# Dense layers of six chunks cut into 32-column strips and run inside the per-sample product units

## The chip, the cores and the metric

One core of a Trainium2 chip runs the whole kernel. The metric is the device time in microseconds (us) of one execution.

## The reference, cut to what matters

```python
e = stack([tbl_k[ids[:, k]] for k in range(26)], axis=1)        # (2048, 26, 128)
all_emb = concatenate([bottom[:, None, :], e], axis=1)          # (2048, 27, 128)
gram = einsum('bfd,bgd->bfg', all_emb, all_emb)                 # 27 x 27 per sample
z = gram[:, TRIU_I, TRIU_J]                                     # 351 pairs per sample
h = concatenate([z, bottom], axis=1)                            # 479 wide
h = maximum(h @ W_top1 + b_top1, 0)                             # 512
h = maximum(h @ W_top2 + b_top2, 0)                             # 256
y = h @ W_top3                                                  # (2048, 1)
```

Everything is float32. Each sample gathers one row of 128 numbers from each of 26 tables, takes all pairwise dot products of its 27 vectors, and runs them through three dense layers (the "tower").

## The kernel before, in words

**Tiles and chunks.** The batch is 16 tiles of 128 samples. Two neighbouring tiles make a chunk (chunks 0 to 6 hold tiles 0 to 13); tiles 14 and 15 are chunks 7 and 8 by themselves. A tower layer works on a chunk, that is on 256 columns (128 for the last two chunks).

**The embedding rows** of a tile come in two ways. Sixteen tables are read by row gathers: GpSimd issues one indirect DMA of 128 rows per table and tile (L361), four to a group, into a ring of ten slots of four (`ROWS_RING`). A group waits only until the group ten places ahead of it has been transposed. TensorE transposes a group, four 128x128 matmuls, in a step called "turn" (L604), and ScalarE copies the result to `embT` (`copy_turn`, L502). Ten small tables are kept on chip and looked up by one-hot matmuls, a step called "pick" (L588, L589, 16 or 20 matmuls of up to 512 columns for several tiles at once). VectorE makes the one-hot operands (L432) and ScalarE copies the result to `hotT` (L494). Tiles 0, 1, 14 and 15 gather 20 tables, the others 16. ScalarE's `stage(t)` copies the looked-up features and the bottom vector (`botT`) of tile t into `embT` (L518, L520). It starts once the products of tile t-1 are done, and waits first for the semaphore `bottom_in` of its chunk. Turns and picks write three PSUM banks in turn (`featP`), so a step waits until the third step before it has been copied.

**The per-sample products** ("gram" steps, L621) are one 128x32 by 128x27 matmul per sample. Sample number `32 q + g` of a tile uses strip q of the array: weights in array columns 32q to 32q+31 and output in PSUM partitions 32q to 32q+31. A tile has two units (u = 0, 1) of 64 matmuls, sixteen for each strip. A float32 matmul is two instructions in the trace (two passes), so a unit shows 128, a layer step of 8 matmuls shows 16. A unit with u = 0 also waits for the copy of its tile's last turn and for `stage`.

**The tower.** "hidden1" (c, y) is half of the first layer of chunk c: two output blocks of four full 128x128 matmuls (L638 with the bottom vectors, L642 with the pairs in `zT`). "hidden2" is the second layer, two output blocks of four matmuls (L657). "y" is the third layer, sixteen passes of 64 columns in four strips (L670), the four passes of one strip ahead of those of the next. Gram, hidden1, hidden2 and y steps share three PSUM banks in turn (`workP`, `WORK`). ScalarE copies out gram u = 0, hidden1 y = 0 and the result; VectorE copies out gram u = 1, hidden1 y = 1 and hidden2 (`ON_ACT`, `ON_DVE`).

**Regrouping.** After the products of a chunk's last tile, SyncE writes the products to DRAM in four DMAs (`write_products`, L278), waits for them, waits until hidden1 of the chunk before has read `zT`, and reads the pairs back in three DMAs (`read_pairs`, L287). For the last chunk half of this is on ScalarE's queue. SyncE also reloads `botT` for chunk c+2 as soon as hidden1 (c, 1) is done (L296).

**The order** is one written-out list, `STEPS`; every engine walks through it in that order and waits on semaphores. In the list below, T is a turn, P a pick, G a gram unit, H1, H2, Y tower steps, written with tile or chunk and part. Tiles 3 to 5 and the end read:

```
T3.0 P16 T3.1 H1(0,1) T3.2 T3.3 P17 G3.0 H2(0) G3.1
Y0 T4.0 P18 T4.1 P19 T4.2 T4.3 G4.0 H1(1,0) G4.1
T5.0 P20 T5.1 H1(1,1) T5.2 T5.3 P21 H2(1) G5.0 P22 G5.1
...
T13.0 P40 T13.1 H1(5,1) T13.2 T13.3 P41 P42 G13.0 P43 G13.1
T14.0 T14.1 H2(5) T14.2 T14.3 T14.4 G14.0 Y5 G14.1
T15.0 T15.1 T15.2 H1(6,0) T15.3 T15.4 G15.0 H1(6,1) G15.1
H2(6) H1(7,0) Y6 H1(7,1) H2(7) Y7 H1(8,0) H1(8,1) H2(8) Y8
```

Of the kernel before, what the change touches and what calls it, by code (L numbers as in the profile page):

```python
# [5 lines left out]
P = 128  # L6
# [5 lines left out]
H1, H2 = 512, 256  # L12
# [91 lines left out]
def dlrm_tower(nc, bottom, ids, hot_ids, tables, w1, b1, w2, b2, w3, scratch, out):  # L104
# [7 lines left out]
    with ExitStack() as ctx:  # L112
# [75 lines left out]
        def tower_steps(t):  # L188

            steps = []  # L190
            for c, tiles in enumerate(CHUNKS[:LAST - 2]):
                if t == tiles[-1] + 1:
                    steps += [("hidden1", c, 0)]
                if t == tiles[-1] + 2:
                    steps += [("hidden1", c, 1)] + ([("hidden2", c, 0), ("y", c, 0)] if c < LAST - 3 else [])
            return steps
# [6 lines left out]

        def window(t):

            picks = [x for x in picks_from(t + 1) if t != 1 or x not in picks_from(2)[:2]]
            tower = tower_steps(t)
            late = [x for x in tower if x[0] == "y"]
            tower = [x for x in tower if x[0] != "y"]
            steps = []  # L210
            if t % 2 == 0:
                steps = picks + tower
            else:
                while picks or tower:
                    steps += picks[:1] + tower[:1]
                    picks, tower = picks[1:], tower[1:]
            steps, middle = steps[:-1], steps[-1:]
            rows = turns(t)
            mixed = []
            while len(rows) > 2:  # L220
                mixed += rows[:1] + steps[:1]
                rows, steps = rows[1:], steps[1:]
            return mixed + rows + steps + [("gram", t, 0)] + middle + [("gram", t, 1)] + late
# [10 lines left out]
        def last_windows():  # L234

            c = LAST - 3
            rows = turns(NT - 2)
            steps = rows[:2] + [("hidden2", c, 0)] + rows[2:] + [("gram", NT - 2, 0), ("y", c, 0), ("gram", NT - 2, 1)]
            rows = turns(NT - 1)
            steps += rows[:3] + [("hidden1", c + 1, 0)] + rows[3:]  # L240
            steps += [("gram", NT - 1, 0), ("hidden1", c + 1, 1), ("gram", NT - 1, 1)]
# [310 lines left out]
        def _(pe):  # L552
# [73 lines left out]
            def hidden1(c, y):  # L626

                step = ("hidden1", c, y)
                n = len(CHUNKS[c]) * P
                half, cols = part(c)  # L630
                wait_work_free(step)
                if y == 0:
                    pe.wait_ge(weights_in, 16 * 5)
                    pe.wait_ge(bottom_in[half], 16 * ((c - (c == LAST)) // 2 + 1))
                for k in range(2):
                    col = slice((2 * y + k) * P, (2 * y + k + 1) * P)
                    acc = workP[:, work_at(step), k * CN:k * CN + n]
                    nc.tensor.matmul(acc, w1_sb[:, 3, col], botT[:, half, cols], start=True, stop=False)  # L638
                    if y == k == 0:
                        pe.wait_ge(z_in[c % 2], 16 * 3 * (c // 2 + 1))  # L640
                    for kt in range(3):
                        last = nc.tensor.matmul(acc, w1_sb[0:K, kt, col], zT[0:K, kt, cols],  # L642
                                                start=False, stop=kt == 2)
                        if k == 1 and kt == 2:
                            last.then_inc(work_full, 1)

            def hidden2(c):

                step = ("hidden2", c, 0)
                n = len(CHUNKS[c]) * P  # L650
                wait_work_free(step)
                wait_work_copied(pe, ("hidden1", c, 0))
                wait_work_copied(pe, ("hidden1", c, 1))
                for o in range(H2 // P):
                    acc = workP[:, work_at(step), o * CN:o * CN + n]
                    for k in range(H1 // P):
                        last = nc.tensor.matmul(acc, w2_sb[:, k, o * P:(o + 1) * P], h1T[:, k, 0:n],  # L657
                                                start=k == 0, stop=k == H1 // P - 1)
                        if o == H2 // P - 1 and k == H1 // P - 1:
                            last.then_inc(work_full, 1)  # L660
# [16 lines left out]
            for step in STEPS:  # L677
# [7 lines left out]
                elif kind == "hidden1":  # L685
                    hidden1(x, y)
                elif kind == "hidden2":
                    hidden2(x)
                else:
                    result(x)  # L690

# [40 lines left out]
```

## Time and profile before

| what | value |
|---|---|
| median of 3 runs | 386.55 us (383.94 to 390.65) |
| span of the profiled execution, first to last instruction | 382.8 us |
| TensorE matmul busy | 344.8 us (90%) |
| GpSimd busy | 260.8 us (68%), in 280 instructions |
| VectorE, ScalarE busy | 225.6 us (59%), 133.2 us (35%) |
| granted TensorE clock, mean | 0.994 |

The profiled execution's own time is not among the three runs; its span is 3.75 us below their median, and the profile counts nothing outside first and last instruction. A busy TensorE is not an engine at its peak: its matmuls overlap, each row's duration includes some 0.2 us of latency, and what a step costs is the distance from its first start to the next step's first start.

### The profile page before, as it was taken

Reading aid. Unit: us, or ns where it says so; the run is one execution under the profiler, and the core shown is the slowest. Engines: PE = TensorE matmul, PEld = TensorE weight load, DVE = VectorE, ACT = ScalarE, POOL = GpSimd, SP = SyncE. Lnnn points to the kernel's source line nnn. Section 1 sums busy time; section 2 is a strip of 40 time slices with the busy share of each in tenths; the row PEclk is TensorE's granted clock in tenths of the full one; section 3 lists DMA queues with packets and bytes.
Section 4 is the critical chain, followed back from the end, with each engine's and each line's share of the span. In section 5 each row is a group of like instructions: output and inputs, shape, how many; then the busy total and the mean of one; then the engine's idle time right before and its main releaser. Section 6 shows DMA issues by size and latency. Waiting matters only on the chain.

```text
span 382.8 us, 12761 instructions
## 1 busy us (share of the span) xinstructions
PE 344.8 (90%) x5800; PEld 296.7 (78%) x5800; DVE 225.6 (59%) x181; ACT 133.2 (35%) x237; POOL 260.8 (68%) x280
## 2 busy tenths in 40 slices
PE   0677799899999999999999999999999989987975
PEld 0666687678887878878888877889888979876865
DVE  4799399999466655669666383647535705410121
ACT  2762453342251425124152334205252435155000
POOL 6777778777777777777777777777777777770000
PEclk9999899999999999999999999999999999999999
DMA  7966214456222532226322362225322632264130
GB/s 211 240 186 137 56 50 109 130 167 159 61 60 67 129 98 57 63 58 136 92 59 69 77 151 59 62 57 123 107 59 69 134 97 68 54 139 96 34 53 2
DMA packets 44602, 36.71 MB, mean 96 GB/s; under 512 B 33324, under 2 KB 38390, under 8 KB 44548
## 3 DMA queue, kind: packets, MB, share of 16 engines
q1 hardware_dynamic: 34169, 17.79, 19.7%
q0 software_dynamic: 8704, 17.84, 17.8%
q8 instruction: 46, 0.75, 0.8%
q10 hardware_dynamic: 1675, 0.26, 0.4%
q14 instruction: 8, 0.07, 0.1%
HBM read 29.67 MB, written 6.20 MB: 94 GB/s over the span
## 4 chain that ended last, share of the span: by engine, by line
PE 78%; DVE 8%; DMA 5%; issue 4%; ACT 3%; SPq 1%; ACTq 1%; DVEq 0%
PE featP L588 18%; PE featP L589 17%; PE workP L621 14%; PE workP L642 10%; PE workP L657 7%; PE featP L604 7%; DVE onehot L432 5%; PE workP L638 4%; DVE hot_lo L447 3%; PE idsP L561 2%; DMA embT<-table 2%; DMA scratch<-gram 1%; DMA w_sb<-table 1%; DMA zT<-scratch 1%; PE workP L670 1%
## 5 line engine op out<-in xcount | busy, mean ns | idle before, releaser
L361 POOL DMA_INDIRECT rows<-table,idx_all x272 | 259.9, 956 | 84.1 <-issue 81.1
L432 DVE TENSOR_TENSOR onehot<-idsP,rowid 125x1536 fp32r<-125x1536 f32 (+4 forms) x115 | 188.2, 1689 | 26.8 <-PE featP L589 25.8
L588 PE MATMUL featP<-onehot,hot_hi 125*128 125x512 f32 (+2 forms) x406 | 145.1, 366 | 15.3 <-DVE hot_lo L447 7.6
L589 PE MATMUL featP<-onehot,hot_lo 125*128 125x512 f32 (+2 forms) x406 | 140.7, 355 | 0.0
L588 PEld LDWEIGHTS featP<-onehot,hot_hi 125*128 125x128 f32 x406 | 78.4, 193 | 25.9 <-DVE hot_lo L447 7.9
L589 PEld LDWEIGHTS featP<-onehot,hot_lo 125*128 125x128 f32 x406 | 78.5, 193 | 7.5
L621 PEld LDWEIGHTS workP<-embT 128*32 128x32 f32 x4096 | 46.0, 110 | 25.9 <-issue 23.2
L621 PE MATMUL workP<-embT 128*32 128x27 f32 x4096 | 55.6, 196 | 11.3 <-issue 6.0
L494 ACT COPY hotT<-featP 128x512 f32<-128x512 f32 (+3 forms) x49 | 22.7, 473 | 96.5 <-PE featP L589 96.5
L642 PE MATMUL workP<-zT,w_sb 126*128 126x256 f32 (+1 forms) x216 | 47.7, 356 | 0.7 <-DMA zT<-scratch 0.7
L518 ACT COPY embT<-hotT 128x512 f32<-128x512 f32 (+1 forms) x44 | 35.7, 877 | 32.6 <-PE workP L621 25.4
L502 ACT COPY embT<-featP 128x512 f32<-128x512 f32 x68 | 38.2, 595 | 21.7 <-PE featP L604 21.2
L367 DVE COPY gram<-workP 128x432 f32<-128x432 f32 x16 | 9.7, 607 | 59.6 <-PE workP L621 53.4
L642 PEld LDWEIGHTS workP<-zT,w_sb 126*128 126x128 f32 x216 | 37.6, 190 | 5.8 <-DMA zT<-scratch 1.4
L604 PE MATMUL featP<-ident,rows 128*128 128x128 f32 x272 | 38.1, 275 | 0.0
L604 PEld LDWEIGHTS featP<-ident,rows 128*128 128x128 f32 x272 | 31.4, 141 | 4.3 <-issue 0.9
L657 PE MATMUL workP<-h1T,w_sb 128*128 128x256 f32 (+1 forms) x144 | 29.8, 360 | 2.7 <-ACT ysb L367 1.9
L657 PEld LDWEIGHTS workP<-h1T,w_sb 128*128 128x128 f32 x144 | 24.6, 190 | 5.8 <-ACT h1T L396 2.0
L394 DVE TENSOR_SCALAR h1T<-workP,b_sb 128x256 f32<-128x256 f32 (+1 forms) x18 | 7.4, 450 | 36.5 <-PE workP L642 36.5
L394 DVE TENSOR_SCALAR h2T<-workP,b_sb 128x256 f32<-128x256 f32 (+1 forms) x18 | 7.4, 450 | 23.9 <-PE workP L657 23.9
L367 ACT COPY gram<-workP 128x432 f32<-128x432 f32 x16 | 8.3, 520 | 36.8 <-PE workP L621 36.8
L638 PE MATMUL workP<-botT,w_sb 128*128 128x256 f32 (+1 forms) x72 | 20.7, 369 | 0.0
(32 smaller groups left out, 96.8 us busy)
## 6 DMA issues: line engine op xcount, KB each, us to landing
scratch<-gram SPq DMA_DIRECT2D x28, 189.0 KB
rows<-table,idx_all POOLq DMA_INDIRECT x272
zT<-scratch SPq DMA_DIRECT2D x21, 126.0 KB
embT<-table SPq DMA_DIRECT2D x2, 560.0 KB
w_sb<-table SPq DMA_DIRECT2D x2, 560.0 KB
botT<-bottom SPq DMA_DIRECT2D x8, 128.0 KB, 2.4
w_sb<-w SPq DMA_DIRECT2D x1, 1024.0 KB
w_sb<-table SPq DMA_DIRECT2D x2, 448.0 KB
```

The source lines that it names most:

```text
L361: nc.gpsimd.indirect_dma_start(rows[:, slot, m, :], None, tables[(COLD + HOT)[GROUP * g + m]], bass.IndirectOffsetOnAxis(ap=idx_all[:, k, ...
L432: nc.vector.tensor_tensor(onehot[:, j % 3, 0:hi - lo, 0:cols], idsP[0:HP, p % 2, 0:cols].unsqueeze(1).to_broadcast([HP, hi - lo, cols]), r ...
L494: op = nc.scalar.copy(hotT[:, n, at:at + (b - a) * P], featP[:, feat_at(step), a * P:b * P])
L502: nc.scalar.copy(embT[:, :, GROUP * g:GROUP * (g + 1)], featP[:, feat_at(step), :].rearrange("p (f b) -> p b f", f=GROUP)).then_inc(feat_f ...
L518: nc.scalar.copy(embT[:, :, NCOLD + a:NCOLD + b], hotT[:, a:b, at:at + P].rearrange("p f b -> p b f"))
L588: nc.tensor.matmul(acc, hot_hi[n][:, c, :], columns, start=c == 0, stop=False)
L589: last = nc.tensor.matmul(acc, hot_lo[n][:, c, :], columns, start=False, stop=c == CUT[n] - 1)
L604: last = nc.tensor.transpose(featP[:, feat_at(step), m * P:(m + 1) * P], rows[:, k % ROWS_RING, m, :], ident[:])
L621: last = nc.tensor.matmul(workP[32 * q:32 * q + 32, work_at(step), m * NF:(m + 1) * NF], embT[:, b, :], embT[:, b, 0:NF], start=True, stop ...
L638: nc.tensor.matmul(acc, w1_sb[:, 3, col], botT[:, half, cols], start=True, stop=False)
L642: last = nc.tensor.matmul(acc, w1_sb[0:K, kt, col], zT[0:K, kt, cols], start=False, stop=kt == 2)
L657: last = nc.tensor.matmul(acc, w2_sb[:, k, o * P:(o + 1) * P], h1T[:, k, 0:n], start=k == 0, stop=k == H1 // P - 1)
```

## The change

The hidden1 and hidden2 steps of chunks 0 to 5 lose their place of their own on TensorE. Each full 128x128 matmul of such a step becomes four matmuls of 32 output columns (`tower_strips`), one for each strip of the array, with the same moving operand. They are issued from inside the gram units, two tiles behind the chunk's last tile for hidden1 and three for hidden2: of the 8 groups of four of a hidden1 step, two go ahead of the gram unit's own waits and six between its matmuls (ahead of m = 2, 4, 6, 9, 11, 13 of 16); of hidden2 four groups go into each of two gram units, one ahead and three between (m = 4, 8, 12). The picks that stood between turns or units are moved, the results Y move one tile later, and hidden1 (6, 1) moves from between the last two gram units to ahead of T15.3. Tiles 2 to 5 and the end then read, with "+" for a unit that carries strips:

```
T2.0 P13 T2.1 P14 T2.2 T2.3 G2.0 P15 G2.1
T3.0 P16 T3.1 T3.2 T3.3 G3.0+H1(0,0) P17 G3.1+H1(0,1)
T4.0 P18 T4.1 T4.2 T4.3 G4.0+H2(0)a P19 G4.1+H2(0)b
T5.0 P20 Y0 T5.1 P21 T5.2 T5.3 G5.0+H1(1,0) P22 G5.1+H1(1,1)
...
T13.0 P40 Y4 T13.1 P41 T13.2 T13.3 P42 G13.0+H1(5,0) P43 G13.1+H1(5,1)
T14.0 T14.1 T14.2 T14.3 T14.4 G14.0+H2(5)a G14.1+H2(5)b
T15.0 T15.1 Y5 T15.2 H1(6,0) H1(6,1) T15.3 T15.4 G15.0 G15.1
```

and the last line of the order is as before.

```diff
+        FUSED = {}
+        for c in range(LAST - 2):
+            t = CHUNKS[c][-1] + 2
+            FUSED[("gram", t, 0)] = (("hidden1", c, 0), 0, 8)
+            FUSED[("gram", t, 1)] = (("hidden1", c, 1), 0, 8)
+            FUSED[("gram", t + 1, 0)] = (("hidden2", c, 0), 0, 4)
+            FUSED[("gram", t + 1, 1)] = (("hidden2", c, 0), 4, 8)
...
             def gram_unit(t, u):
 
                 step = ("gram", t, u)
+                tower, first, end = FUSED.get(step, (None, 0, 0))
+                ahead = (end - first) // 4
+                if tower:
+                    if first == 0:
+                        wait_tower(tower)
+                    for j in range(first, first + ahead):
+                        tower_strips(tower, j)
                 wait_work_free(step)
...
+                between = {}
+                for j in range(first + ahead, end):
+                    between[(j - first - ahead + 1) * (G // 2) // (end - first - ahead + 1)] = j
                 for m in range(G // 2):
+                    if m in between:
+                        tower_strips(tower, between[m])
                     for q in range(Q):
...
+            def tower_strips(step, j):
+
+                k, i = j // 4, j % 4
+                n = len(CHUNKS[step[1]]) * P
+                for q in range(Q):
+                    strip = slice(32 * q, 32 * q + 32)
+                    weights, moving = operands(step, k, i, strip)
+                    last = nc.tensor.matmul(workP[strip, work_at(step), k * CN:k * CN + n], weights, moving,
+                                            start=i == 0, stop=i == 3)
+                if j == 7:
+                    last.then_inc(work_full, 1)
```

`wait_tower` holds the waits that `hidden1` and `hidden2` had; for hidden1 the wait for `zT` now stands ahead of the first matmul. Chunks 6, 7 and 8 keep full 128x128 matmuls.

## Rows read from the trace of the kernel before

**Rows 1.** The page: span, and busy time, share and instructions by engine
```profile
span 382.8 us, 12761 instructions
PE 344.8 (90%) x5800; PEld 296.7 (78%) x5800; DVE 225.6 (59%) x181; ACT 133.2 (35%) x237; POOL 260.8 (68%) x280
```
**Rows 2.** Timeline of TensorE, tile 3: start us, length us, step, count
```profile
109.49 0.60 PE L638 MATMUL workP<-botT,w_sb 128*128 128x256 f32 x2
...
112.95 1.04 PE L604 MATMUL featP<-ident,rows 128*128 128x128 f32 x8
...
118.72 1.82 PE L621 MATMUL workP<-embT 128*32 128x27 f32 x128
120.47 3.72 PE L657 MATMUL workP<-h1T,w_sb 128*128 128x256 f32 x16
124.12 1.82 PE L621 MATMUL workP<-embT 128*32 128x27 f32 x128
```
**Rows 3.** Timeline of TensorE, the result step Y5 inside tile 14
```profile
343.06 0.44 PE L670 MATMUL workP<-h2T,w_sb 128*32 128x64 f32 x15
...
343.30 0.22 PE L670 MATMUL workP<-h2T,w_sb 128*32 128x64 f32 x1
343.31 1.26 PE L621 MATMUL workP<-embT 128*32 128x27 f32 x68
```
**Rows 4.** Weight loads of two gram units, G3.0 and G15.1
```profile
118.72 1.26 PEld L621 LDWEIGHTS workP<-embT 128*32 128x32 f32 x111 [0.36 <-issue]
...
358.65 1.18 PEld L621 LDWEIGHTS workP<-embT 128*32 128x32 f32 x128 [0.33 <-issue]
```
**Rows 5.** Timeline of TensorE and ScalarE, front of tile 4
```profile
126.07 2.47 ACT L518 COPY embT<-hotT 128x512 f32<-128x512 f32 x3 [4.67 <-PE workP L621]
...
136.71 1.03 PE L604 MATMUL featP<-ident,rows 128*128 128x128 f32 x8
...
137.34 1.07 ACT L502 COPY embT<-featP 128x512 f32<-128x512 f32 x2
...
138.51 1.86 PE L621 MATMUL workP<-embT 128*32 128x27 f32 x128 [0.77 <-issue]
```
**Rows 6.** SyncE's bottom load after H1(0,1), and its time to landing
```profile
113.15 0.34 SPq L296 DMA_DIRECT2D botT<-bottom  x1
...
DMA to landing us min/median/max: 2.6/2.6/2.6
```
**Rows 7.** GpSimd's gathers by their line: durations, first and last start, idle time
```profile
L361 POOL DMA_INDIRECT rows<-table,idx_all x272: 940/945/2107, 3.2 to 344.8; - x136
...
  PE featP L604: 0.9, 3
```
**Rows 8.** Gather packets (count, MB, share) in two windows, 346 to 348.2 and 346 to 349
```profile
q0 software_dynamic: 31, 0.07, 10.5%
...
q0 software_dynamic: 32, 0.07, 7.7%
```
**Rows 9.** Timeline of TensorE (PE), VectorE (DVE) and SyncE (SPq), tile 14 to the end of the products
```profile
334.70 1.09 PE L604 MATMUL featP<-ident,rows 128*128 128x128 f32 x8
...
335.49 4.23 SPq L278 DMA_DIRECT2D scratch<-gram  x4
343.12 2.33 SPq L287 DMA_DIRECT2D zT<-scratch  x3
...
348.56 1.56 PE L642 MATMUL workP<-zT,w_sb 126*128 126x256 f32 x6 [0.67 <-DMA zT<-scratch]
...
351.69 1.04 PE L604 MATMUL featP<-ident,rows 128*128 128x128 f32 x8
353.79 0.39 PE L621 MATMUL workP<-embT 128*32 128x27 f32 x25 [1.06 <-issue]
...
358.76 0.88 DVE L394 TENSOR_SCALAR h1T<-workP,b_sb 128x256 f32<-128x256 f32 x2 [12.01 <-PE workP L642]
...
359.87 3.72 PE L657 MATMUL workP<-h1T,w_sb 128*128 128x256 f32 x16
```

More of the change, by code:

```diff
@@ L184, in dlrm_tower @@
         y_stored = [sem(f"y_stored_{b}") for b in range(2)]
[L188 to L196, printed above, removed]
+        FUSED = {}
[5 more added lines that the diff above has]
+            FUSED[("gram", t + 1, 1)] = (("hidden2", c, 0), 4, 8)
+        IN_GRAM = {step for step, _, _ in FUSED.values()}
         def turns(t):
@@ L202, in picks_from, with unit @@
             return [("pick", p, 0) for p in range(NPICK) if PICKS[p][1] == t]
+        def unit(t, u):
+            step = ("gram", t, u)
+            if step not in FUSED:
+                return [step]
+            tower, _, end = FUSED[step]
+            return ([tower] if end == 8 else []) + [step]
         def window(t):
             picks = [x for x in picks_from(t + 1) if t != 1 or x not in picks_from(2)[:2]]
[L207 to L217, printed above, removed]
             rows = turns(t)
@@ L220, in window @@
             while len(rows) > 2:
-                mixed += rows[:1] + steps[:1]
-                rows, steps = rows[1:], steps[1:]
-            return mixed + rows + steps + [("gram", t, 0)] + middle + [("gram", t, 1)] + late
+                mixed += rows[:1] + picks[:-1][:1]
+                rows, picks = rows[1:], picks[:-1][1:] + picks[-1:]
+            steps = mixed + rows + picks[:-1] + unit(t, 0) + picks[-1:] + unit(t, 1)
+            y = [("y", CHUNK_OF[t] - 2, 0)] if t % 2 == 1 and CHUNK_OF[t] >= 2 else []
+            return steps[:2] + y + steps[2:]
         def first_window():
@@ L236, in last_windows @@
             c = LAST - 3
[L237 to L238 removed]
+            steps = turns(NT - 2) + unit(NT - 2, 0) + unit(NT - 2, 1)
             rows = turns(NT - 1)
[L240 to L241 removed]
+            steps += rows[:2] + [("y", c, 0)] + rows[2:3]
+            steps += [("hidden1", c + 1, 0), ("hidden1", c + 1, 1)] + rows[3:]
+            steps += [("gram", NT - 1, 0), ("gram", NT - 1, 1)]
             steps += [("hidden2", c + 1, 0), ("hidden1", c + 2, 0), ("y", c + 1, 0), ("hidden1", c + 2, 1),
@@ L629, in hidden1, with operands @@
+            def operands(step, k, i, out):
+                kind, c, y = step
                 n = len(CHUNKS[c]) * P
                 half, cols = part(c)
[L631 to L660, printed above, removed]
+                if kind == "hidden2":
+                    return w2_sb[:, i, k * P + out.start:k * P + out.stop], h1T[:, i, 0:n]
@@ L662, in result, with tower @@
+            def tower(step):
+                wait_tower(step)
+                for j in range(8):
+                    k, i = j // 4, j % 4
+                    n = len(CHUNKS[step[1]]) * P
+                    weights, moving = operands(step, k, i, slice(0, P))
+                    last = nc.tensor.matmul(workP[:, work_at(step), k * CN:k * CN + n], weights, moving,
+                                            start=i == 0, stop=i == 3)
+                last.then_inc(work_full, 1)
             def result(c):
@@ L684, in _ @@
                     gram_unit(x, y)
[L685 to L689, printed above, removed]
+                elif kind == "y":
                     result(x)
+                elif step not in IN_GRAM:
+                    tower(step)
 def kernel(**inputs):
```

17 lines of the change are left out of this document (15 added, 2 removed).

## The prediction

> **What bounds the kernel now.** I read the page first: TensorE is busy for 344.8 of 382.8 us, GpSimd for 260.8 [rows 1]. The timeline of TensorE shows how full the middle is: in tile 3 each step begins as the last one's pipeline empties [rows 2]. So from tile 3 to tile 13 a microsecond taken off TensorE's stream is a microsecond of lead. But GpSimd's rows say something the busy share hides: 272 gathers, the first at 3.2 us, the last at 344.8, and TensorE made them wait 0.9 us in all [rows 7]. That is (344.8 - 3.2) / 271 = 1.26 us per gather. GpSimd never waits for TensorE; it is a second stream with a pace of its own, and its last rows are what the last turn, T15.4, needs. Behind tile 15 stands a tail that hangs on the last products: G15.1 ends at about 359.9 (start of the next step), the span at 382.8 [rows 9, 1], so 22.9 us follow. The order there is unchanged, and I leave that at 22.9.
>
> **What a layer step and a gram unit cost now.** From start to start a hidden2 step takes 124.12 - 120.47 = 3.65 us between gram units; a hidden1 step between turns takes 112.95 - 109.49 = 3.46 [rows 2]. With sixteen passes of 256 columns that is 0.216 us a pass. A gram unit takes 120.47 - 118.72 = 1.75 us for 128 passes, 1.64 from first to last start (length 1.82 less 0.19 of latency). Its sixteen matmuls per strip could go faster: after the gathers have stopped, G15.1 takes 359.87 - 358.65 = 1.22 us [rows 4, 9]. Its weight loads run without a gap there, against a gap between 111 and the last 17 in G3.0 [rows 4].
>
> **Do four 32-column strips run side by side?** Everything hangs on it, and the trace of before has no 256-column strip pass. The nearest row is the result step: sixteen passes of 64 columns, four per strip. At 0.216 us per 256 columns a pass of 64 takes 0.054, and sixteen one after another 0.86 us. The trace has the first at 343.06, the last at 343.30, and a gram pass right behind [rows 3]: 0.24 us, which is four passes per strip, 4 x 0.054 = 0.22, with all four strips at work. They read different columns at the same time, so neither the moving operand nor the issue order held them apart. I therefore take a strip step at the time of a full one, 16 x 0.216 = 3.46 us per strip. The bounds are 3.46 from this row and 4 x 3.46 = 13.8 if long passes of strips don't overlap.
>
> The Trainium skill, TensorE: Matmul & The Clock Gate, section Part 3: Packing small matmuls, speaks for the idea and against this order of it: matmuls in different column groups run concurrently, but all start and end strictly in program order. By its rule the second pass of strip 0 would hold up the first of strip 1; what that would give here is a rival below. By that rule the result step would take some 0.7 us, and the trace's 0.24 [rows 3] disagrees.
>
> **The sum for TensorE's stream up to the end of G13.1.** Before and after, this stretch holds the same work: twelve hidden1 steps, five hidden2 steps, the same gram units, turns, picks and results. Fused are 12 gram units with hidden1 and 10 with half a hidden2 (tiles 3 to 13).
> - Before: six hidden1 at 3.66 inside the gram pairs (a hundredth over hidden2's 3.65 there), six at 3.46, five hidden2 at 3.6, 22 units at 1.75: 22.0 + 20.8 + 18.0 + 38.5 = 99.3.
> - After, best case: a strip is busy with tower passes for 17 x 3.46 = 58.8, and its share of the gram passes costs 22 x 1.1 = 24.2 (G15.1's pace: 1.29 less 0.19 in [rows 4, 9], about 1.1): 83.0. Saved: 16.3.
> - After, worst case with strips side by side: gram passes keep 1.64, plus 0.1 per unit to change over: 58.8 + 36.1 + 2.2 = 97.1. Saved: 2.2.
> - I take 1.2 + 0.1 per gram unit, near the best end: its gaps now fall under 0.2 us passes that are already queued. 58.8 + 28.6 = 87.4. Saved: 11.9.
>
> Against it stand new stalls.
> - Fronts of the gram units. G4.0 waits for ScalarE's copy of T4.3: T4.2 starts at 136.71, T4.3 0.43 later, G4.0 at 138.51, when the two copies begun at 137.34 are done [rows 5]. That is 1.37 after T4.3's start, where a turn followed by something else takes 0.4: a stall of 1.0. Before, tiles 4, 8 and 12 have it (3.0 in all); in the others a pick or layer step stands there. After, no pick stands there in tiles 2 to 12. Cover is one strip group (2 x 0.216 = 0.43) in tiles 4 to 12, even, two groups (0.86) in the odd ones, none in tile 2: 1.0 + 5 x 0.57 + 5 x 0.14 = 4.6. Net -1.6.
> - The bottom load. L296 waits for hidden1 (c, 1), now at the end of tile 2c+3, right ahead of `stage(2c+4)`, which waits for it on ScalarE. Issue to landing is 2.6 us [rows 6]; `stage(4)` started 0.3 us after the gram unit [rows 5], so it will start some 2.1 later, and behind it on ScalarE wait the copies of T4.0, P18, T4.1 to T4.3. `stage` with its copies fills until 5.0 us after the unit, then five copies of 0.55 to 0.6: T4.3 is copied at about 8.0, against 7.5 by TensorE's order alone. That costs 0.4 in tiles 4 and 8 and, with a shorter pick, about 1.3 in tile 12; tiles 6 and 10 have two picks for cover. Net -2.1.
> - Five results now stand between 128-column steps instead of behind a gram unit: -0.2 each, -1.0.
>
> Lead at the end of G13.1: 11.9 - 1.6 - 2.1 - 1.0 = 7.2 us; with the ends of the gram term -2.5 to 11.6. SyncE's write and read of a chunk start 0.9 later where VectorE first copies hidden1 (0.88, the like of H1(6,1)'s copy [rows 9]); two tiles of slack hide that, except in chunk 6.
>
> **Tiles 14 and 15.** Let X be the end of G13.1 (334.70 before). The pairs of chunk 6 reach `zT` at 348.56, X + 13.9 [rows 9], by writes issued from 335.49 and reads from 343.12; after, some 0.6 later for the extra copy, X + 14.5. TensorE meanwhile: ScalarE's stage and five copies let G14.0 start at about X + 6.7 (bottom at 2.4, staging 1.6, five copies of 0.55), the two fused units take 2.4 + 2.9, three turns and Y5 1.8: X + 13.8. So H1(6,0) starts at X + 14.5. Two full steps of 3.46 and one turn, and T15.4 starts at X + 21.8. Its transposes (0.60) and copy take 1.2 until G15.0; before it was 353.79 - 352.12 = 1.67 (T15.4 starts 0.43 after T15.3's 351.69), since the copy of H1(6,0) stood ahead. Two gram units back to back at 1.22 and G15.1 ends at X + 25.4, against X + 25.2 before. So the lead comes through, less 0.2, if nothing else holds T15.4.
>
> **GpSimd's limit.** The last gather is issued at 344.8 + 0.95 = 345.7, and its last packet moves between 348.2 and 349: 31 packets until 348.2, 32 until 349 [rows 7, 8]. TensorE can't move that. T15.4 then starts at 348.3 at the earliest against 352.12: 3.8 us. Hidden1 (6, 1) no longer stands between the gram units (3.65), and the copy is free 0.4 earlier: at most 7.9 to 8.0 us of gain in the whole. This is reached with a lead of 8.2 or more. My lead of 7.2 gives 7.0, and the units of before were partly longer than the 1.75 I counted, which puts it a little higher. I forecast a gain of 7.3 us: span 375.5. With the 3.75 between span and median, 379.2 us against 386.55, a ratio of 0.981.
>
> **Rivals.**
> 1. The gathers decide. Lead 8.2 to 12: the end is pinned 7.9 us earlier, 378.6. For it: the 16.3 of the best case, and strips that swallow the gaps. The trace would show T15.4 starting at 348.3 with a wait for its rows.
> 2. The gram passes are not hidden and ScalarE's late staging costs double: lead 0 to 3, time 384 to 387. For it: the queue may not run ahead far enough; against it, in Y5 passes of all four strips started within the time of one queue of four [rows 3].
> 3. Strips start in program order, so of two passes of one strip the second holds up the next strip. Each group of four matmuls then takes 4 x 0.216 us instead of 2 x 0.216, and a layer step 6.9 instead of 3.46: 17 x 3.46 = 59 us on top, less the 12 saved: near 434 us. This is the slower side, and it decides as soon as passes of different strips can't overtake. Against it: [rows 3], but those passes are a quarter as long. The rule of the Trainium skill quoted above gives this time.
> 4. The change doesn't do what it says: long strips don't overlap at all, 17 x 10.4 = 177 us on top, near 560. Only the 27- and 64-column rows speak against it, but clearly.
>
> **How the numbers follow.** Within 2% is about what a measurement of this kernel can tell from no change; 2% is 7.7 us, close to the limit of the gathers, so the two first signs share the chance. Forecast (gain 3 to 7.7): 0.42. Rival 1, with gains of 7.7 or a little more: 0.38. Rival 2 and small losses: 0.12. Rival 3: 0.06; rival 4: 0.02. So faster by over 2% gets 0.40 (rival 1 and what the forecast's own spread lends or takes), within 2% gets 0.52, slower 0.08. The range reaches from the pinned end less a spread of 0.7% (the runs of before lie within 1% of their median) to rival 2: 375.8 to 386.5.
>
> **What would show it.** Each strip step and its gram unit in 4.5 to 4.9 us from start to start; T4.3 to G4.0 with idle time released by ScalarE; botT landing about 2.5 us after the end of an odd tile and `stage` waiting for it; gathers unchanged, last at 344.8; T15.4 at 348 to 350. The prediction is wrong if fused units take over 5.2 us, or if a one-hot or a copy behind the new waits on VectorE, which I cost at nothing since it is busy for 59% [rows 1], holds a pick.

## The result and the profile after

The changed kernel takes 392.22 us (median of 20 runs, 387.16 to 398.26) against 385.83 for the kernel before (20 runs), 1.7% more. The ratios here and below leave out the runs that took over 1.5% longer than the fastest of the same kernel, ten of the twenty here; that gives 1.0102, with a 95% interval of 1.0068 to 1.0137. Either way the kernel is 1 to 2% slower where 2% faster was forecast. The profiled execution has a span of 391.3 us (a run of 393.08, a little above the median), so its 8.5 us more than [rows 1] show where time goes rather than how much the median moved.

The page (span, busy time by engine) answers [rows 1]:
```profile
span 391.3 us, 14498 instructions
PE 343.1 (88%) x6664; PEld 283.3 (72%) x6664; DVE 224.8 (57%) x181; ACT 131.1 (34%) x237; POOL 260.9 (67%) x280
```
TensorE's busy time hardly moved, for 864 more matmuls and 864 more weight loads.

I cut the execution at the same points of the work in every profile: the middle, T2.0 to T14.0, and the end of the products, T14.0 to the end of G15.1. Busy time of each engine in these two stretches, first before, then after:
```profile
82.40:334.70 252.30, 246.78 (x4220) 210.04 (x4218) 151.36 (x114) 86.50 (x159) 190.71 (x202) 1.00 0.35 86
334.70:359.90 25.20, 21.75 (x620) 18.81 (x617) 2.97 (x6) 10.40 (x21) 8.49 (x9) 1.00 0.43 91
```
```profile
80.50:339.00 258.50, 244.04 (x5044) 197.24 (x5034) 149.56 (x112) 84.44 (x159) 195.42 (x208) 0.99 0.34 85
339.00:369.40 30.40, 23.18 (x677) 18.79 (x665) 3.70 (x8) 10.30 (x21) 5.30 (x6) 0.94 0.37 79
```
The first numbers are the stretch, its length and TensorE's busy time. The middle grew from 252.3 to 258.5 us where 245.1 was forecast, the end from 25.2 to 30.4 where 25.4 was. In both, TensorE's busy time is within 2.8 us of before: the stream got holes. Together the two stretches grew by 11.4 us; the part ahead of T2.0 was 1.8 us shorter in this execution and the tail 1.1 us.

**What the fused units cost.** G5.1 with H1(1,1) begins with its first strips and ends where T6.0 begins (timeline of TensorE after; answers [rows 2]):
```profile
164.69 0.64 PE L668 MATMUL workP<-botT,w_sb 128*32 128x256 f32 x8
...
169.35 0.66 PE L602 MATMUL featP<-ident,rows 128*128 128x128 f32 x4
```
That is 4.66 us for a hidden1 step and a gram unit that took 5.2 to 5.4 before. All ten units with hidden1 behind a pick took 4.65 or 4.66. So the strips do run side by side. The two that stand behind a row of turns took 4.96 (G3.0) and 6.08 (G7.0).

**Holes without a semaphore.** The weight loads of G2.0 (which has no strips) and of G4.0 in the changed kernel, with the idle time before each group in brackets:
```profile
92.90 0.21 PEld L631 LDWEIGHTS workP<-embT 128*32 128x32 f32 x13
93.30 0.26 PEld L631 LDWEIGHTS workP<-embT 128*32 128x32 f32 x17 [0.20 <-issue]
95.49 0.30 PEld L631 LDWEIGHTS workP<-embT 128*32 128x32 f32 x14 [1.92 <-issue]
95.85 0.29 PEld L586 LDWEIGHTS featP<-onehot,hot_hi 125*128 125x128 f32 x1
...
135.91 0.12 PEld L668 LDWEIGHTS workP<-h1T,w_sb 128*32 128x32 f32 x3 [1.95 <-issue]
```
In the middle of a unit, with nothing to wait for, TensorE stands for almost 2 us. The position of these holes gives the cause away. Counting every TensorE record of the trace in order of start (weight loads, matmuls, semaphore waits), holes of over 1 us within a unit come after 1472, 1984, 3520, 5312, 6080, 10432, 12480 and 12992 records. All of these leave the same remainder, 192, when divided by 256: the distances are 512, 1536, 1792, 768, 4352, 2048 and 512. The DMA part of the trace, asked for a window around the hole in G2.0, shows one packet of a queue of its own:
```profile
q8 instruction: 1, 0.02, 2.0%
```
In the record of packets it has 16 KB and runs from 92.87 to 94.18; in the whole run there are 52 of them, for 13,497 TensorE records, and 46 in the kernel before, for 11,760. TensorE's instructions come in pages of 256, and a hole is a page that has not arrived. The times of the packets agree: in each of these eight places the first record behind the hole starts 2.3 to 2.9 us after a packet of this queue started. In the 16 traces of this study other than that of the kernel before there are 71 holes of over 1 us at page ends, and every one ends 2.2 to 3.0 us after the start of a packet; in none of the 17 is there a hole of over 0.7 us inside a unit at another remainder. The eight holes add up to 13.4 us, measured from the start of one record to the start of the next (1.12 ahead of T2.0; 2.01, 2.05, 1.13, 1.41 and 2.10 in the middle; 1.82 and 1.71 in the end); before, the count finds 2.2 us in three holes, none over 1 us (0.66, 0.62, 0.91).

The Trainium skill, Runtime: NRT & Kernel Launch, section Instruction fetch mechanics, states that instructions are refilled in 16 KiB blocks of 256, fetched by DMA, and calls the cost of crossing a block boundary mostly hidden. The trace agrees with the size; in the eight places above the fetch was not hidden, for 13.4 us of 391.3.

A hole costs more than itself. TensorE's timeline after the one in G2.0 shows the pick's matmuls 0.43 us apart, against 0.23 elsewhere:
```profile
96.87 0.63 PE L586 MATMUL featP<-onehot,hot_hi 125*128 125x512 f32 x1
97.29 0.63 PE L587 MATMUL featP<-onehot,hot_lo 125*128 125x512 f32 x1
```
The granted clock there was 0.50 of full speed (window 96 to 98), the lower level. P15 took 6.36 us instead of 5.0.

**The bottom load.** SyncE's issue, what ScalarE waited for, and the total of these waits (answers [rows 5, 6]):
```profile
124.35 0.34 SPq L294 DMA_DIRECT2D botT<-bottom  x1
...
126.73 2.48 ACT L516 COPY embT<-hotT 128x512 f32<-128x512 f32 x3 [6.44 <-DMA botT<-bottom]
...
ACT embT L516 <- DMA botT<-bottom: 40.1, 6, 7.4
```
Staging starts about 2.4 us after the unit, as forecast; the 40.1 us are idle time of ScalarE that mostly would be there anyhow. But its queue then holds TensorE: 3.01 us between T14.2 and T14.3 (timeline of TensorE; answers [rows 9]), and 0.8 to 2.0 us ahead of a pick or turn of tiles 6, 8, 10 and 12.
```profile
343.57 1.13 PE L602 MATMUL featP<-ident,rows 128*128 128x128 f32 x8 [3.01 <-ACT embT L500]
```
Behind this wait, from 344.6 to 348.0, the granted clock was again 0.50, as behind the hole in G2.0; the 0.94 of the end is from there.

**The gathers** didn't move, first and last start as in [rows 7]:
```profile
L359 POOL DMA_INDIRECT rows<-table,idx_all x272: 940/944/2111, 3.2 to 344.9; - x136
```

### The profile page after: what moved, and what is told of

It is laid out like the page before. It is cut to its first block, busy times and chain, and to the rows that moved or that the text cites. A ratio compares the mean times of both kernels' runs of the same rounds, so it can differ in the third digit from the quotient of the medians.

```text
span 391.3 us, 14498 instructions
## 1 busy us (share of the span) xinstructions
PE 343.1 (88%) x6664; PEld 283.3 (72%) x6664; DVE 224.8 (57%) x181; ACT 131.1 (34%) x237; POOL 260.9 (67%) x280
## 4 chain that ended last, share of the span: by engine, by line
PE 74%; ACT 7%; DVE 7%; DMA 6%; issue 6%; SPq 0%; DVEq 0%; ACTq 0%
PE workP L668 17%; PE featP L586 17%; PE featP L587 15%; PE workP L631 11%; PE featP L602 6%; PE workP L680 6%; DVE onehot L430 4%; ACT embT L516 4%; DMA botT<-bottom 3%; DVE hot_lo L445 2%; PE idsP L559 1%; DMA embT<-table 1%; DMA w_sb<-table 1%; ACT embT L500 1%; PE workP L692 1%
## 5 line engine op out<-in xcount | busy, mean ns | idle before, releaser
L631 PEld LDWEIGHTS workP<-embT 128*32 128x32 f32 x4096 | 70.6, 112 | 40.4 <-issue 25.4
L631 PE MATMUL workP<-embT 128*32 128x27 f32 x4096 | 69.8, 194 | 16.6 <-issue 13.3
L516 ACT COPY embT<-hotT 128x512 f32<-128x512 f32 (+1 forms) x44 | 35.7, 875 | 65.8 <-DMA botT<-bottom 40.1
L668 PE MATMUL workP<-zT,w_sb 126*32 126x256 f32 x576 | 42.5, 382 | 0.0
L602 PEld LDWEIGHTS featP<-ident,rows 128*128 128x128 f32 x272 | 30.5, 141 | 8.3 <-ACT embT L500 5.5
L668 PE MATMUL workP<-h1T,w_sb 128*32 128x256 f32 x384 | 34.1, 401 | 1.7 <-issue 1.7
L394 ACT ACTIVATE h1T<-workP,b_sb 128x256 f32<-128x256 f32 (+1 forms) x18 | 7.1, 446 | 38.4 <-PE workP L668 24.6
L559 PE MATMUL idsP<-hot_idf,identR 128*128 128x512 f32 (+2 forms) x44 | 16.0, 368 | 4.1 <-DVE hot_idf L418 4.1
L668 PEld LDWEIGHTS workP<-zT,w_sb 126*32 126x32 f32 x576 | 14.8, 111 | 2.1
L668 PE MATMUL workP<-botT,w_sb 128*32 128x256 f32 x192 | 15.2, 386 | 0.0
```

Of the source, the lines that this page charges most:

```text
L516: nc.scalar.copy(embT[:, :, NCOLD + a:NCOLD + b], hotT[:, a:b, at:at + P].rearrange("p f b -> p b f"))
L559: nc.tensor.matmul(idsP[:, p % 2, 0:cols], identR[:, p:p + 1].to_broadcast([P, P]), hot_idf[:, 0:cols], start=True, stop=True).then_inc(sp ...
L602: last = nc.tensor.transpose(featP[:, feat_at(step), m * P:(m + 1) * P], rows[:, k % ROWS_RING, m, :], ident[:])
L631: last = nc.tensor.matmul(workP[32 * q:32 * q + 32, work_at(step), m * NF:(m + 1) * NF], embT[:, b, :], embT[:, b, 0:NF], start=True, stop ...
L668: last = nc.tensor.matmul(workP[strip, work_at(step), k * CN:k * CN + n], weights, moving, start=i == 0, stop=i == 3)
```

## The experiments

Ratios are to the kernel before on the same chip, with 95% intervals. "Middle" and "end" are the stretches above; before has 252.3 and 25.2 us. "Holes" is the sum of holes over 0.5 us at page ends in the profiled execution, after the first 60 us. The last three columns are of one execution each: a_ahead and c_ahead_r5 are the same kernel, and their middles differ by 3.6 us.

| run | ratio | middle | end | holes |
|---|---|---|---|---|
| changed kernel | 1.010 (1.007 to 1.014) | 258.5 | 30.4 | 13.4 |
| a_shift64 | 1.016 (1.006 to 1.026) | 255.1 | 32.1 | 13.6 |
| a_bot3 | 0.999 (0.994 to 1.003) | 248.3 | 29.8 | 11.2 |
| a_full | 1.017 (1.007 to 1.027) | 259.5 | 26.8 | 6.1 |
| b_strips | 1.021 (1.012 to 1.030) | 258.3 | 31.0 | 9.9 |
| a_tail | 1.015 (1.011 to 1.019) | 251.9 | 30.1 | 14.4 |
| a_tail_s64 | 1.003 (0.998 to 1.007) | 251.4 | 29.8 | 8.5 |
| a_tail_s128 | 1.014 (1.009 to 1.019) | 251.1 | 30.2 | 13.1 |
| b_shift128 | 1.024 (1.018 to 1.029) | 252.2 | 30.3 | 7.9 |
| b_pad104 | 1.014 (1.006 to 1.022) | 252.4 | 30.3 | 5.3 |
| t_pad152 | 0.990 (0.981 to 0.998) | 249.5 | 27.7 | 8.4 |
| t_ahead_pad | 0.993 (0.986 to 1.001) | 246.5 | 30.3 | 7.7 |
| a_ahead | 0.987 (0.980 to 0.994) | 247.2 | 30.1 | 9.9 |
| c_ahead_r5 | 0.983 (0.974 to 0.992) | 250.8 | 27.6 | 8.7 |
| c_cover | 0.996 (0.993 to 0.999) | 247.8 | 28.6 | 11.0 |
| c_all | 0.994 (0.990 to 0.998) | 245.2 | 31.7 | 3.2 |

**a_shift64: do the holes follow the instruction count?**
```diff
                 spread_ids(p)
+            for _ in range(32):
+                nc.tensor.matmul(featP[:, 2, 0:P], identR[:, 0:1].to_broadcast([P, P]), hot_idf[:, 0:P],
+                                 start=True, stop=True)
             for step in STEPS:
```


> The changed kernel with 32 extra small matmuls (64 TensorE instructions: weight load and matmul each) in the idle start of TensorE, ahead of the first look-up; they write a bank that is overwritten later. Theory P (instruction pages): TensorE's instructions come in 16 KB pages of 256; the long gaps in the changed kernel (2.01, 2.05, 1.13, 1.41, 2.10, 1.82, 1.71 us) stand at every 256th instruction, where a page had not arrived. With 64 instructions more in front, every gap must move 64 instructions earlier in the work: none of the old places keeps its gap, all new gaps over 1 us stand again at the same residue of 256 in the instruction count, and the sum of such gaps changes by some us either way (10 to 17 us). Rival theory W (the gaps are waits of the work itself: a semaphore, a bank, a copy): the gaps stay in the same units (G2.0, G4.0, G6.0, G7.0, G12.0, G14.1, G15.1) with their lengths, time unchanged. Time by P: ratio to before 0.99 to 1.03.

All nine holes of over 0.5 us stand again after a number of records with remainder 192, though every unit now comes 64 records later. Weight loads of G6.0 around its hole, changed kernel first, then a_shift64:
```profile
183.64 0.42 PEld L631 LDWEIGHTS workP<-embT 128*32 128x32 f32 x14
185.10 0.26 PEld L631 LDWEIGHTS workP<-embT 128*32 128x32 f32 x18 [1.03 <-issue]
```
```profile
183.62 0.17 PEld L631 LDWEIGHTS workP<-embT 128*32 128x32 f32 x9 [2.14 <-issue]
183.69 0.13 PEld L668 LDWEIGHTS workP<-h1T,w_sb 128*32 128x32 f32 x3
```
The holes in G2.0 and G7.0 are gone and new ones stand in G3.0 and G14.0. Those in G4.0, G6.0, G12.0, G14.1 and G15.1 stayed in their units, since a unit is longer than 64 records, but each stands 64 records earlier in the work (in G6.0 behind 86 of its 128 gram weight loads, 110 in the changed kernel), and their lengths changed (2.05 to 0.77 in G4.0, 1.13 to 2.24 in G6.0). So the expectation that no unit keeps its hole was too strong; what decides is the place within the work, and it moved with the count. A wait of the work itself would have stayed at its instruction. Theory W falls.

**a_bot3: the late load alone.**
```diff
-        botT = sb("botT", [P, 2, CN])
+        botT = sb("botT", [P, 3, CN])
...
-                elif kind == "hidden1" and y == 1 and x + 2 < LAST:
+                elif kind == "hidden1" and y == 1 and x + 3 < LAST:
                     sp.wait_ge(work_full, WORK[step] + 1)
-                    load_bottom(x + 2)
+                    load_bottom(x + 3)
```


> The changed kernel with three buffers for the bottom vectors in place of two, each loaded one chunk earlier, so that ScalarE's staging of an even tile no longer waits for a load issued at the end of the odd tile before. Theory B (this wait is a large part of the loss): staging starts 0.3 us after the gram unit instead of 2.4; the stalls of TensorE in front of the turns and gram units of tiles 4, 8, 10, 12 (1.2 to 2.3 us after T8.1, T10.1, T12.1, 3.6 after T14.2) shrink by 0.9 to 2 each, 6 to 8 us in all: ratio to before 0.990 to 0.998. Rival theory P alone (the missing instruction pages are all of it): the wait of ScalarE goes, the time falls by less than 2 us: ratio 1.005 to 1.01.

ScalarE's staging now starts right behind the unit (compare the line with 6.44 above):
```profile
123.65 2.12 ACT L517 COPY embT<-hotT 128x512 f32<-128x512 f32 x2 [4.37 <-PE workP L632]
```
Ratio 0.999, between the two expectations: 1.1% of the time, by the two ratios, was this wait. TensorE's waits ahead of P24, T8.2, P34 and T12.2 (0.95, 0.78, 1.99, 1.05 us over the usual distance) are gone, that before T14.3 fell from 3.0 to 1.0. Of the 10.2 us by which the middle shrank, these four are 4.8; 3.4 are the hole in G2.0 and the half clock behind it, which this execution didn't have.

**a_full: the order without strips.**
```diff
-                    for j in range(first, first + ahead):
-                        tower_strips(tower, j)
+                    for j in range(first, end):
+                        tower_full(tower, j)
+                    ahead = end - first
```


> The changed order, but each layer step of chunks 0 to 5 at full width (16 passes of 128x128), ahead of its gram unit instead of in strips inside it. TensorE's instruction count falls back to that of before. Theory P: gaps of missing pages fall from 13 us to 2 to 5, while each of 22 units loses the overlap (4.66 becomes about 5.3): +13 us of stream, -9 of gaps: 1 to 5 us slower than the changed kernel, ratio to before 1.013 to 1.025. Rival theory S (strips cost the time, the order is harmless): faster than the changed kernel, ratio about 1.00.

As expected. Holes fell to 6.1 us and the time stayed where it was, within the intervals: what strips gain and what their instructions cost are of one size. But 4.1 us of holes were left in the middle, against 0.6 before (2.66 in G2.0, 1.39 in G6.0): the new order makes holes without a single strip.

**b_strips: the strips without the order.**
```diff
+                        for i in range(4):
...
+                            for q in range(Q):
+                                a = col.start + 32 * q
+                                w = w1_sb[:, 3, a:a + 32] if i == 0 else w1_sb[0:K, i - 1, a:a + 32]
+                                m = botT[:, half, cols] if i == 0 else zT[0:K, i - 1, cols]
+                                last = nc.tensor.matmul(workP[32 * q:32 * q + 32, work_at(step), k * CN:k * CN + n], w, m,
+                                                        start=i == 0, stop=i == 3)
```
(and the same for hidden2)

> The kernel before, in its own order, with only the layer matmuls of chunks 0 to 5 cut into four 32-column strips. Both theories say a strip step alone takes 3.45 to 3.6 us from start to start, as a full one. Theory P: 1728 more instructions on TensorE, so more units in which 256 of them pass within 3.5 us; gaps at every 256th rise from 2.2 us in all to 4 to 8: ratio 1.005 to 1.015. Rival theory S (strips are no slower and instructions are free): ratio 1.000.

TensorE's timeline, H1(0,1) between two turns:
```profile
109.19 0.64 PE L646 MATMUL workP<-botT,w_sb 128*32 128x256 f32 x8
...
112.79 1.09 PE L604 MATMUL featP<-ident,rows 128*128 128x128 f32 x8
```
A strip step takes 3.60 us against 3.46 in [rows 2]: rivals 3 and 4 of the prediction fall. In this trace the first passes of the four strips start within 20 ns of each other, and the next four 0.22 us later. 17 steps at 0.14 are 2.4 us, and the holes are 7.7 us more than before; the span of this execution grew by 10.4. The loss of 2% is more than the expected 0.5 to 1.5%, though its interval reaches down to 1.2%.

**a_tail, a_tail_s64, a_tail_s128: the end.** a_tail is a_bot3 with the last two tiles as before, the others have 32 and 64 extra matmuls in front.
```diff
-            steps = turns(NT - 2) + unit(NT - 2, 0) + unit(NT - 2, 1)
+            rows = turns(NT - 2)
+            steps = rows[:2] + [("hidden2", c, 0)] + rows[2:] + [("gram", NT - 2, 0), ("y", c, 0), ("gram", NT - 2, 1)]
             rows = turns(NT - 1)
-            steps += rows[:2] + [("y", c, 0)] + rows[2:3]
-            steps += [("hidden1", c + 1, 0), ("hidden1", c + 1, 1)] + rows[3:]
-            steps += [("gram", NT - 1, 0), ("gram", NT - 1, 1)]
+            steps += rows[:3] + [("hidden1", c + 1, 0)] + rows[3:]
+            steps += [("gram", NT - 1, 0), ("hidden1", c + 1, 1), ("gram", NT - 1, 1)]
```


> Three bottom buffers as in a_bot3, and for tiles 14 and 15 the order and the full-width layer steps of the kernel before (hidden2 of chunk 5 between T14.1 and T14.2, hidden1 (6,1) between the last two gram units); strips stay in tiles 3 to 13. In a_bot3 the stretch T2.0 to T14.0 took 248.3 us against 252.3 before, but T14.0 to the end of G15.1 29.8 against 25.2, with page gaps of 2.27 and 1.93 where two gram units stand back to back. Theory P with the tail as cause: the second stretch returns to 25 to 26, the time falls by about 4 us: ratio to before 0.983 to 0.992. Rival: chunk 6's regrouping, not the order, holds the tail (a copy there waited 6.0 us for the DMA of the products): it stays at 28 or more, ratio 0.995 to 1.00.

> a_tail with 64 more TensorE instructions in its idle start, so that page ends fall 64 instructions earlier in the work. Theory P: the gaps at page ends move to other units and their sum changes by 2 to 5 us in either direction, the time with it. Rival W: no change from a_tail (within 1 us).

> a_tail with 128 more TensorE instructions in its idle start. Theory P: again other units, sum of gaps between 4 and 14 us; the three a_tail kernels differ by 2 to 6 us from best to worst, in the order of their gap sums. Rival W: all three alike.

A miss, and a useful one: with the old order the end still took 30.1 us, with holes of 1.71 and 2.42. So the order of the end was not the cause. a_tail equals a_bot3 up to T14.0, yet its middle took 251.9 against 248.3, with holes of 9.6 against 5.7 in it: one profile tells a sum of holes only to some 3 to 4 us. a_tail_s64, the same work with every page end elsewhere, is faster than a_tail by 1.2%, and the intervals don't overlap (theory W, no change, falls). That the three kernels rank by their holes (8.5, 13.1 and 14.4 us, ratios 1.003, 1.014, 1.015) says little more: the last two ratios can't be told apart, and a_tail_s128 is no clean case, as 64 extra matmuls delay the start: T2.0 comes at 88.9, 82.3 in a_tail.

**b_shift128 and b_pad104: was the kernel before lucky?** The first has 64 extra matmuls in front, the second 26 tiny ones ahead of G14.0:
```diff
                 wait_work_free(step)
+                for _ in range(26 if step == ("gram", NT - 2, 0) else 0):
+                    nc.tensor.matmul(workP[0:32, work_at(step), 0:NF], ident[:, 0:32], ident[:, 0:NF],
+                                     start=True, stop=True)
```


> The kernel before with 128 more TensorE instructions in its idle start. Theory P with luck: the 2.6 us of page gaps of before are a lucky place of the page ends; elsewhere they are 4 to 8 us, ratio 1.005 to 1.015. Theory P with density: in the order of before each gram unit (256 instructions in 1.75 us) is followed by a slow step, so a page seldom runs out wherever it ends: gaps stay under 4 us, ratio 0.997 to 1.004.

> The kernel before with 26 tiny matmuls (104 TensorE instructions, under 1 us) in front of G14.0, where TensorE waits 0.8 us for a copy in any case; they write a bank that G14.0 overwrites. It moves the page ends of tiles 14 and 15 by 104 instructions and nothing else, to where a_tail has them. Theory P: the stretch T14.0 to the end of G15.1 goes from 25.2 to 29 to 30.5 us with gaps of 1.5 to 3 us at two or three page ends, the stretch T2.0 to T14.0 stays at 252: ratio to before 1.010 to 1.014. Rival W (the tail of the other kernels was long because of chunk 6's regrouping or the order): 25.2 to 26, ratio 1.000 to 1.003.

b_shift128 lost 2.4%, of which 4.9 us are its late start; its middle stayed at 252.2 and its end went to 30.3. b_pad104 has no such flaw: 104 instructions in an idle place make the kernel before 1.4% slower. Its two stretches (before had 252.3 and 25.2), G14.1's matmuls behind its one hole in the kernel before, and b_pad104's weight loads in G14.1 and G15.1:
```profile
81.60:334.00 252.40, 246.09 (x4229) 209.74 (x4218) 151.49 (x114) 86.47 (x159) 190.79 (x203) 1.00 0.34 86
334.00:364.20 30.20, 25.36 (x670) 21.78 (x668) 2.97 (x6) 10.49 (x21) 8.86 (x10) 0.94 0.37 76
```
```profile
345.28 0.71 PE L621 MATMUL workP<-embT 128*32 128x27 f32 x59 [0.72 <-issue]
```
```profile
344.98 0.42 PEld L624 LDWEIGHTS workP<-embT 128*32 128x32 f32 x38 [1.19 <-issue]
...
357.45 0.28 PEld L624 LDWEIGHTS workP<-embT 128*32 128x32 f32 x22 [2.34 <-issue]
```
The extra matmuls themselves delay G14.0 by 0.7 us; the other 4 are pages (holes of 4.2 us in the end, 0.9 before), and clock at 0.94 where it was 1.00. So the 25.2 us that I took as the cost of the end was a lucky place of page ends. The middle of before was no such luck: it took 252.3 and 252.2 us at the two places of the page ends that were tried.

**t_pad152: can the luck be restored?** a_tail with 38 of the tiny matmuls, which puts the page ends of the last tiles where before has them.

> a_tail with 38 tiny matmuls (152 instructions) in front of G14.0, which puts the page ends of tiles 14 and 15 where the kernel before has them. Theory P: T14.0 to the end of G15.1 falls from 30.1 to 25 to 26.5 us, the rest as in a_tail: 4 us faster than a_tail, ratio to before 1.000 to 1.006. Rival W: stays at 30, ratio 1.013 or more.

The end took 27.7 us against 30.1 for a_tail, half of what was expected: 2.4 us less, or 0.6%, for 152 instructions more. The ratio, 0.990 against 1.015, says more than that and should not be believed for it: it rests on two of four runs (the median of all four, 384.92 against 385.82, is 0.998), and in the profiles the start and the middle, which the padding can't touch, are 1.7 and 2.4 us shorter too.

**a_ahead, t_ahead_pad, c_ahead_r5: more slow passes ahead of the dense ones.**
```diff
-                ahead = (end - first) // 4
+                ahead = (end - first) // 4 if u else 4
```


> a_bot3 with four strip groups ahead in the u = 0 units, the changed kernel's own tail. Theory P: faster than a_bot3 (0.9987) by 1 to 4 us in the stretch T2.0 to T14.0, tail as before at 30: ratio to before 0.988 to 0.998. Rival (lost overlap): ratio 1.000 to 1.004.

> t_pad152 with four strip groups ahead of the waits of each u = 0 unit instead of one or two, so that more slow passes lie between the turns and the dense gram passes and cover ScalarE's copy. The long page gaps of the middle stood in G2.0, G4.0, G6.0, G7.0, G12.0, all units behind a row of turns, none behind a pick. Theory P: their sum falls from 7 to 10 us to 2 to 6: stretch T2.0 to T14.0 of 244 to 249 us, ratio to before 0.980 to 0.996. Rival: the overlap lost in the units (0.2 to 0.5 us each) eats it: 250 to 252, ratio 1.00.

> The kernel of a_ahead again (ratio 0.987, interval 0.980 to 0.994), with more runs. It should hold at 0.984 to 0.992. If it comes out at 0.995 or more, the gaps of missing pages differ so much from run to run that one comparison says little.

a_ahead, a_bot3 with this line, came out at 0.987 (0.980 to 0.994), clear of the changed kernel and a little better than expected. c_ahead_r5, the same kernel again, has 0.983 (0.974 to 0.992), but from two of its six runs; the median of all six is 383.95 us against 384.9, a ratio of 0.998, and by that the recorded doubt holds: one comparison says little. It is faster than the changed kernel; whether it beats the kernel before by 1% is not shown. G4.0, G6.0, G7.0 and G12.0 took 4.0, 3.5, 4.7 and 3.6 us where the changed kernel has 5.6, 4.5, 6.1 and 5.5. t_ahead_pad is t_pad152 with this line; its middle, 246.5, was shorter, as expected, but its end had holes of 0.88 and 2.49 and took 30.3 again.

**c_cover and c_all: a pick ahead of the units behind turns.**
```diff
+            held = picks[-2:] if t > 1 and len(picks) == 3 else picks[-1:]
+            picks = picks[:len(picks) - len(held)]
             while len(rows) > 2:
-                mixed += rows[:1] + picks[:-1][:1]
-                rows, picks = rows[1:], picks[:-1][1:] + picks[-1:]
+                mixed += rows[:1] + picks[:1]
+                rows, picks = rows[1:], picks[1:]
+            picks = picks + held
```


> a_bot3 with one pick moved from between the turns to ahead of the u = 0 unit in tiles 2, 5, 6, 9 and 10 (those with three picks). No instruction is added or removed. Theory P, with the turn rows as its place: units behind a pick have shown no page gap over 1 us in the middle, so G2.0 and G6.0 lose theirs (2.0 with 1.4 of half clock behind it, and 1.2), and the 0.5 us waits for ScalarE's copy in tiles 2, 6, 10 go too: 3 to 6 us less in T2.0 to T14.0 than the 248 to 252 of a_bot3 and a_tail; ratio to before 0.985 to 0.995. Rival: page gaps don't care what stands ahead, only where the page ends: the same sum of gaps in other units, ratio 0.997 to 1.00.

> c_ahead_r5 with the picks of c_cover, and with full-width layer steps back between the gram units of tiles 14 and 15, so that no two gram units stand next to each other. Theory P: T14.0 to the end of G15.1, 30 us with 4 to 5 us of gaps in a_ahead, falls to 26 to 28 (H2(5) now stands behind G14.0, so it no longer fills ScalarE's copies); T2.0 to T14.0 at 241 to 246; ratio to before 0.970 to 0.983, near the limit that the last gather sets. Rival: gaps return elsewhere, ratio 0.985 to 0.99.

In c_cover the units that got a pick (tiles 2, 5, 6, 9, 10) have no hole; of these a_bot3 had one in G6.0 (1.20) and a_tail in G2.0 and G6.0. Those that still stand behind turns have (2.32 in G4.0, 1.80 in G7.0, 1.70 in G12.0). The sum, 11.0 us against 11.2 in a_bot3, did not fall, and the middle is 0.5 us shorter than in a_bot3 where 3 to 6 were expected: 0.996 is next to what the rival said. c_all, which also has four groups ahead and layer steps between the last gram units, has a middle of 245.2 us with a single hole of 0.51. But in G15.0 a page was late once more:
```profile
350.58 1.02 PEld L635 LDWEIGHTS workP<-embT 128*32 128x32 f32 x106 [1.27 <-issue]
354.21 0.28 PEld L635 LDWEIGHTS workP<-embT 128*32 128x32 f32 x22 [2.61 <-issue]
```
and hidden1 (6,1) behind it ran in part at half clock. The end took 31.7 us where 26 to 28 was expected, and the kernel is at 0.994 where 0.970 to 0.983 was. The expectation for the middle held, that for the end failed, by that one hole of 2.7 us and the clock behind it.

## Why the prediction was wrong

**Strips side by side: right.** A strip step alone takes 3.60 us (3.46 forecast), a hidden1 unit behind a pick 4.66 (4.76 forecast), the second half of a hidden2 step with its gram unit 2.97 to 3.17 (3.03).

**The sum had no term for a TensorE that runs out of instructions: this step failed.** Each of the 22 fused units got the same 1.3 us for its gram passes, since "its gaps now fall under 0.2 us passes that are already queued", and the list of new stalls holds semaphore waits alone. In the ten hidden1 units behind a pick that was right. In G4.0, G6.0, G7.0 and G12.0, and in G2.0, which has no strips, all behind a row of turns, nothing was queued: a page of 256 instructions had not arrived. G7.0 took 6.08 us, over the 5.2 that the prediction named as a sign of being wrong. That put 8.7 us of holes into the middle, where before had 0.6, and 1.4 us of half clock behind G2.0. The short gap of [rows 4] in G3.0, 0.18 us, was no sign of it: it does not stand at a page end, and what makes it stays open.

Strips and order both have a part. Strips make 1,728 more TensorE instructions and put 384 into 4.66 us, one page per 3.1 us, where before a gram unit of 256 was followed by a step of 32 in 3.5 us; alone (b_strips) they leave 4.4 us of holes in the middle. The new order, with its u = 0 units behind turns, leaves 4.1 alone (a_full). Together it is 8.7. The gain was there: c_all, nearly without holes, has the middle at 245.2 us, against 245.1 forecast, though with three helps that the change lacks (bottom load, strips ahead, picks).

**The bottom load: mechanism right, size off.** Forecast were 2.1 us in the middle and nothing at tile 14; the four waits it caused are 4.8 us there and about 2 at T14.3. I had costed tiles 6 and 10 at nothing, since they have two picks; but the second of them (P24, P34) needs the bank of the tile's first turn, and that turn's copy stands behind the late staging on ScalarE. Rival 2 had named this as costing double.

**The end: its price was taken from a lucky profile.** 25.4 us forecast, 30.4 measured, with holes of 1.82 and 1.71 and the wait at T14.3. b_pad104 shows that the order of before has 30 as well once its page ends move; two gram units in a row in the new order are not needed for it.

**GpSimd's limit** was never reached in the changed kernel: T15.4 started at 363.5. In c_all it started at 348.9, 0.6 us behind the bound at 348.3, but right behind T15.3 and with no wait for its rows. So no run shows the gathers holding TensorE there, and the limit stays an estimate.

The terms, added up with hindsight, come near: middle 245.1 - 0.6 (the hole that before has already) + 8.7 + 1.4 + (4.8 - 2.1) = 257.3 against 258.5 measured; the end 25.4 - 0.9 + 1.82 + 1.71 + 2.0 makes 30.0 against 30.4, without a price for the half clock from 344.6 on.

**What stays open.** From a packet's start to the first instruction of its page it is 2.2 to 3.0 us in every hole. What sets the start of the packet, and with it whether the page is late, and why this differs between executions of the same code by 3 to 4 us in the sum of holes, was not settled. I didn't vary the load on the DMA engines.

## What to carry to other kernels

Count instructions, not only time. In this kernel TensorE ran dry where it went through its small gram matmuls right behind a row of turns: there the rest of a page was used up before the next one's packet, 2.2 to 3.0 us from its start to the first instruction, was through. Splitting matmuls buys overlap with instructions. Before believing a 1% difference, shift the instruction stream by some tens of instructions and see whether it stays; here 104 idle instructions cost 1.4%, and 64 at the start gained 1.2% (a_tail_s64 against a_tail). Repeat a small gain before believing it: the same kernel came out at 0.987 and, by all its runs, at 0.998. A load that moves with its consumer's predecessor needs its own look: one more buffer was worth 1.1%.

## What was not expected of the hardware

TensorE's instructions come in pages of 256 (16 KB in one packet of 0.9 to 1.6 us), fetched so shortly ahead that a page can be late: holes of 0.5 to 3.3 us. In all kernels of this study the holes of over 1 us within a unit's dense passes stand at the same remainder of 256 in the count of records, 71 in the 16 traces, each ending 2.2 to 3.0 us after a packet's start. A hole of about 2 us was followed by a granted clock of 0.50 for about 3 us in some executions (P15: 6.36 us instead of 5.0), which makes a missed page cost up to 3.4 us.
